# A fused attention and feed-forward block: another order of the token stage, weights of the tail loaded in the last attention steps, and two normalisations on ScalarE

## The diff under test

The token stage gets another order of calls on all engines: the small constants are loaded ahead of the last two token groups, VectorE normalises the first group before it takes up the constants, each transposition of tokens moves ahead by about one group, GpSimd finds the roots of all token groups before it rotates keys, and the first queries are rotated on VectorE. The second unit's projection moves from the token stage to attention step 0, and the turning of its queries from step 0 to step 3. The tail's buffers are laid over other buffers than before (the list of buffers is left out below). Eight of the twelve blocks of gate and up weights are loaded, two per step, in steps 38 to 41 of the last pair; three of their conversions and the first two splits of attended values are put in its last six steps. TensorE starts the first attended chunk with two exponentials outstanding. The two normalisations of the first chunk move from VectorE to ScalarE, with a small shift operation on VectorE.

```diff
...
+        if p == 0 and k == 0:
+            found = [("project", 1)]
+        elif p == 0 and k == 3:
+            found = [("turn_query", 1)]
+        return found
...
-            for g in range(2, 4):
-                sp.dma_start(x_in[:, 4 * g:4 * g + 4], x_v[g]).then_inc(s[f"x_in{g}"], 16)
             sp.dma_start(wscale[:, 0:C], kv_norm_w.partition_broadcast(P)).then_inc(s["const_in"], 16)
             for half_ in range(2):
                 sp.dma_start(wcol[half_ * C:(half_ + 1) * C, :],
                              kv_norm_w.rearrange("(p a) -> p a", a=1)).then_inc(s["const_in"], 16)
+            for g in range(2, 4):
+                sp.dma_start(x_in[:, 4 * g:4 * g + 4], x_v[g]).then_inc(s[f"x_in{g}"], 16)
...
+            def load_gate_up(t):
+                w, n = (wq_gate, wq_up)[t // HT], t // 2
+                rows = min(P, HID - t % HT * P)
+                sp.dma_start(w_int[0:rows, n % 4, t % 2 * D:(t % 2 + 1) * D],
+                             w[t % HT * P:t % HT * P + rows, :]).then_inc(s[f"wint_in{n % 4}"], 16)
...
+                    elif p == PAIRS - 1 and STEPS - 10 <= k < STEPS - 6:
+                        if k == STEPS - 10:
+                            sp.wait_ge(s["projected"], PAIRS * UNITS)
+                            sp.wait_ge(s["q_lo_ok"], PAIRS * UNITS)
+                            sp.wait_ge(s["roped"], PAIRS * UNITS)
+                        for t in range(2):
+                            load_gate_up(2 * (k - (STEPS - 10)) + t)
+            sp.wait_ge(s["gmapped"], PAIRS + 1)
+            sp.wait_ge(s["wflt_ok"], 1)
+            load_gate_up(8)
+            load_gate_up(9)
+            load_scales()
+            sp.wait_ge(s["wflt_ok"], 2)
+            load_gate_up(10)
+            load_gate_up(11)
             sp.wait_ge(s["exped"], PAIRS * STEPS)
             sp.wait_ge(s["maxed"], PAIRS * STEPS)
-            sp.wait_ge(s["q_lo_ok"], PAIRS * UNITS)
-            sp.wait_ge(s["roped"], PAIRS * UNITS)
-            sp.wait_ge(s["gmap_ok"], PAIRS)
-            sp.wait_ge(s["w_split"], PAIRS)
...
+            sp.dma_start(x_res[:, :, :], x_v[0]).then_inc(s["xres_in"], 16)
+            sp.dma_start(sdown[:, :], s_down.partition_broadcast(P)).then_inc(s["scales_in"], 16)
+            n = 12
...
             token_roots(2)
-            latent_roots(0)
-            rope_keys(0, chained)
             token_roots(3)
-            latent_roots(1)
-            rope_keys(1, chained)
-            latent_roots(2)
-            rope_group(0, small_tile(0), 1, chained)
-            pool.wait_ge(s["roped"], 1)
-            rope_keys(2, chained)
-            latent_roots(3)
-            rope_keys(3, chained)
-            rope_group(1, small_tile(1), 2, chained)
+            for g in range(4):
+                rope_keys(g, chained)
+                latent_roots(g)
...
             turn_x(0)
+            turn_x(1)
             latents(0)
-            turn_x(1)
             turn_latents(0)
             latents(1)
             turn_x(2)
             turn_latents(1)
             turn_keys(0)
             latents(2)
+            turn_x(3)
             pe.wait_ge(s["w_split"], 1)
             project(0)
             turn_latents(2)
             turn_keys(1)
-            turn_x(3)
             latents(3)
             pe.wait_ge(s["roped"], 1)
             turn_query(0)
+            turn_latents(3)
             turn_keys(2)
-            turn_latents(3)
+            pe.wait_ge(s["k_lo_ok"], 3)
             pe.wait_ge(s["q_lo_ok"], 1)
-            project(1)
-            pe.wait_ge(s["k_lo_ok"], 3)
             score(0)
             pe.wait_ge(s["xT_lo_ok"], 4)
             score(1)
-            reader = [("qn_ok", 2)]
+            reader = [("q_lo_ok", 1)]
...
-                    if not before and g >= LAG:
+                    if not before and LAG <= g < PAIRS * STEPS - 1:
                         add_values(g - LAG)
...
-            pe.wait_ge(s["exped"], PAIRS * STEPS)
-            pe.wait_ge(s["maxed"], PAIRS * STEPS)
+            pe.wait_ge(s["exped"], PAIRS * STEPS - 2)
...
             def between_first(q):
-                if 1 <= q <= LAG:
+                if q <= LAG:
                     add_values(PAIRS * STEPS + q - 1 - LAG)
+                if q == 1:
+                    pe.wait_ge(s["exped"], PAIRS * STEPS)
                 if 1 <= q <= 6:
                     turn_gate_up(q - 1)
...
-            for n in range(6, 9):
+            for n in range(6, 8):
                 turn_down(n)
             def first_tokens(q):
+                if q == 1:
+                    turn_down(8)
...
             normalise_tokens(0)
             high_x(0)
             normalise_tokens(1)
+            high_x(1)
             take_turned_latents(0)
-            high_x(1)
+            normalise_tokens(2)
             take_latents(0)
-            normalise_tokens(2)
             take_turned_latents(1)
             high_x(2)
             take_latents(1)
+            normalise_tokens(3)
             high_keys(0)
             high_values(0)
             take_turned_latents(2)
+            high_x(3)
             take_queries(0, 1)
-            normalise_tokens(3)
             take_latents(2)
             high_keys(1)
             high_values(1)
-            high_x(3)
             take_turned_latents(3)
             high_queries(0, 1)
             high_keys(2)
+            take_latents(3)
             high_values(2)
-            take_latents(3)
-            take_queries(1, 2)
             exponentials(0)
...
+                    if p == PAIRS - 1 and STEPS - 6 <= k < STEPS - 4:
+                        act.wait_ge(s["projected"], PAIRS * UNITS)
+                        high_out(k - (STEPS - 6), out_T[:, k - (STEPS - 6), 0:512], 1)
...
+            def normalise(n, src, done):
+                act.wait_ge(s["lshift_ok"], n + 1)
+                for t in range(4):
+                    m = act.activation(z[:, t, :], src[:, t, :], ACT.Identity, bias=lshift[:, t:t + 1], scale=lrstd[:, t:t + 1])
+                m.then_inc(s[done], 1)
             high_outs(1, range(2))
-            for n in range(6, 9):
+            for n in range(6, 8):
                 high_down(n)
-            high_outs(1, range(2, PAIRS))
+            normalise(0, scores[:, 1].rearrange("p (t d) -> p t d", d=D), "z1_ok")
+            high_outs(1, range(2, 4))
+            high_down(8)
+            high_outs(1, range(4, 6))
+            normalise(1, y1, "z_ready")
+            high_outs(1, range(6, PAIRS))
             high_tokens(0)
             take_attended(1)
...
+            token_shifts(0)
+            token_variances(1, link)
             dve.wait_ge(s["const_in"], 48)
             dve.wait_ge(s["ones_ok"], 4)
             dve.tensor_scalar(wscale[:, :], wscale[:, :], SCALE, None, ALU.mult).then_inc(s["wscale_ok"], 1)
-            token_shifts(0)
-            token_variances(1, link)
             dve.wait_ge(s["wscale_ok"], 1)
             take_absorbed(1)
             token_shifts(1)
             low_x(0)
             token_variances(2, link)
+            low_x(1)
             token_shifts(2)
-            low_x(1)
+            token_variances(3, link)
             latent_squares(0, link)
-            token_variances(3, link)
             token_shifts(3)
             scale_keys(0)
             low_x(2)
             low_keys(0)
             low_values(0)
             scale_keys(1)
+            low_x(3)
+            dve.wait_ge(s["qn_ok"], 1)
+            dve.wait_ge(s["table_in"], 32)
+            two = slice(small_tile(0), NT - small_tile(0), NT - 1 - 2 * small_tile(0))
+            cos = cos_sb[:, two, None, :].to_broadcast([P, 2, 2, ROPE // 2])
+            sin = sin_sb[:, two, None, :].to_broadcast([P, 2, 2, ROPE // 2])
+            even, odd = qn[:, 0, :, :, C:P:2], qn[:, 0, :, :, C + 1:P:2]
+            dve.tensor_tensor(rope_d[:, 0], even, cos, ALU.mult)
+            dve.tensor_tensor(rope_d[:, 1], odd, sin, ALU.mult)
+            dve.tensor_tensor(rope_d[:, 2], even, sin, ALU.mult)
+            link(dve.tensor_tensor(rope_d[:, 3], odd, cos, ALU.mult))
+            dve.tensor_tensor(even, rope_d[:, 0], rope_d[:, 1], ALU.subtract)
+            dve.tensor_tensor(odd, rope_d[:, 2], rope_d[:, 3], ALU.add).then_inc(s["roped"], 1)
             latent_squares(2, link)
             low_keys(1)
             low_values(1)
-            scale_keys(2)
-            low_x(3)
...
             low_queries(0, 1)
+            scale_keys(2)
             low_keys(2)
-            low_values(2)
-            latent_squares(3, link)
             dve.wait_ge(s["ident_ok"], 6)
             maxima(0)
+            latent_squares(3, link)
+            low_values(2)
+            maxima(1)
             scale_keys(3)
...
+                    if p == PAIRS - 1 and STEPS - 5 <= k < STEPS - 2:
+                        to_float(k - (STEPS - 5))
+                    if p == PAIRS - 1 and k >= STEPS - 2:
+                        low_out(k - (STEPS - 2))
```

(119 more changed lines are left out.)

## The computation

```python
x = x + layernorm(attention(layernorm(x)))       # x: 1 x 2048 x 256, f32
x = x + layernorm(ffn(layernorm(x)))

def attention(x):                                # 16 heads, latent width 64, rope 64, value 128
    q_nope, q_pe = split(x @ wq.T);  q_pe = rope(q_pe)
    kv_lat, k_pe = split(x @ wkv_a.T);  k_pe = rope(k_pe)
    kv = rmsnorm(kv_lat) * kv_norm_w
    scores = ((q_nope @ wkv_b_nope) @ kv.T + q_pe @ k_pe.T) * SCALE    # causal
    out = (softmax(scores) @ kv) @ wkv_b_value
    return out @ wo.T

def ffn(x):                                      # hidden 704; integer weights, zero point 128
    return lin(silu(lin(x, gate)) * lin(x, up), down)
```

## The kernel as it stood

| what | value |
|---|---|
| time, median of 3 runs (lowest to highest) | 1051.47 us (1051.33 to 1053.66) |
| the profiled execution: time, span | 1048.37 us, 1046.5 us |
| busy: PE, DVE, ACT, POOL | 976.8, 876.4, 804.6, 585.4 us |

### Profiler output for the unedited kernel

One profiled execution on the slowest core, in us unless ns is written; L12 is line 12 of the kernel. 1 busy time (PEld: TensorE's weight loads), 2 busy tenths in 40 slices (PEclk: granted clock), 3 DMA queues, 4 the chain that ended last, 5 costly groups with the idle time before them and its releaser, 6 DMA issues.

```text
span 1046.5 us, 28067 instructions
## 1 busy us (share of the span) xinstructions
PE 976.8 (93%) x10846; PEld 841.7 (80%) x10846; DVE 876.4 (84%) x1647; ACT 804.6 (77%) x1246; POOL 585.4 (56%) x974
## 2 busy tenths in 40 slices
PE   3779999999999999999999999999999977999997
PEld 2579878898889888988988898889888855787775
DVE  4489989998999899989998998999899976656674
ACT  3479889999999889989989999999999954333321
POOL 3546655566556556655565566566556764456522
PEclk9789999999999999999999999999999989999998
DMA  5059989999999999989989998999899972000100
GB/s 124 1 113 218 191 154 187 197 196 178 191 203 180 189 189 200 192 179 204 194 175 184 197 206 170 201 201 176 182 174 203 197 174 72 1 23 19 40 21 20
DMA packets 594193, 159.98 MB, mean 153 GB/s; under 512 B 580880, under 2 KB 593808, under 8 KB 594064
## 3 DMA queue, kind: packets, MB, share of 16 engines
q1 hardware_dynamic: 594064, 158.23, 79.2%
HBM read 13.47 MB, written 2.10 MB: 15 GB/s over the span
## 4 chain that ended last, share of the span: by engine, by line
PE 62%; DVE 23%; POOL 6%; issue 3%; DMA 3%; ACT 2%; SPq 1%; POOLq 0%; DVEq 0%; ACTq 0%
PE scores L734 9%; PE scores L736 8%; PE scores L735 8%; DVE prob L1371 7%; DVE scores L1363 6%; PE latent L760 5%; PE latent L762 4%; PE latent L761 4%; PE shared L641 4%; PE scores L641 3%; PE shared L642 3%; PE shared L643 3%; PE scores L642 2%; PE scores L643 2%; DVE negmax L1366 2%
## 5 line engine op out<-in xcount | busy, mean ns | idle before, releaser
L1371 DVE TENSOR_TENSOR prob<-prob 128x640 f16<-128x640 f32 (+7 forms) x384 | 375.9, 979 | 0.7 <-ACT prob L1002 0.7
L1065 ACT ACTIVATE prob<-scores,negmax 128x640 f32<-128x640 f32 (+7 forms) x384 | 330.7, 861 | 25.2 <-DVE negmax L1366 14.2
L1002 ACT ACTIVATE prob<-prob 128x640 f16<-128x640 f32 (+7 forms) x384 | 310.3, 808 | 26.9 <-DMA probT<-prob 1.5
L734 PE MATMUL scores<-kT_hi,q_hi 128*128 128x512 f32 (+2 forms) x688 | 272.3, 396 | 0.1
L1363 DVE CUSTOM_DVE_ANT_0 scores<-scores,mask 128x640 f32<-128x640 f32 (+7 forms) x256 | 219.6, 858 | 48.0 <-PE scores L736 47.8
L760 PE MATMUL latent<-v_hi,probT 128*128 128x65 f16 x2176 | 243.1, 197 | 5.5 <-ACT raw_out L1002 3.4
L760 PEld LDWEIGHTS latent<-v_hi,probT 128*128 128x128 f16 x2176 | 196.6, 97 | 55.1 <-issue 31.8
L736 PE MATMUL scores<-kT_hi,q_lo 128*128 128x512 f32 (+2 forms) x688 | 240.3, 349 | 0.0
L761 PE MATMUL latent<-v_lo,probT 128*128 128x64 f16 x2176 | 239.6, 192 | 0.0
L735 PE MATMUL scores<-kT_lo,q_hi 128*128 128x512 f32 (+2 forms) x688 | 239.1, 348 | 0.0
L762 PE MATMUL latent<-v_hi,probT 128*128 128x65 f16 x2176 | 238.2, 193 | 0.0
(11 more groups left out here) (193 smaller groups left out, 1813.2 us busy)
## 6 DMA issues: line engine op xcount, KB each, us to landing
probT<-prob SPq DMA_TRANSPOSE x384, 3.7
out_T<-L_attn_x SPq DMA_DIRECT2D x4, 512.0 KB, 5.3
wqn<-L_attn_wq SPq DMA_DIRECT2D x8, 256.0 KB, 3.8
wo_sb<-L_attn_wo SPq DMA_DIRECT2D x16, 128.0 KB, 2.7
x_res<-L_attn_x SPq DMA_DIRECT2D x4, 512.0 KB, 4.0
out<-result SPq DMA_DIRECT2D x8, 256.0 KB, 2.1
wqr<-L_attn_wq SPq DMA_DIRECT2D x16, 64.0 KB, 2.9
w_int<-L_ffn_wq_down SPq DMA_DIRECT2D x2, 352.0 KB, 4.1
```

The costliest lines, as they stand in the source:

```text
L734: pe.matmul(dst, qh, kh, start=True, stop=False)
L1002: return act.activation(dst, src, ACT.Copy, **kw)
L1065: act.activation(prob[:, g % PROB_SLOTS, 0:w], scores[:, g % SCORE_SLOTS, st["first"]:st["first"] + w], ACT.Exp, bias=negmax[:, r, part:pa ...
L1371: dve.tensor_tensor(split_of(g, 1), prob[:, g % PROB_SLOTS, 0:w], split_of(g, 0), ALU.subtract)\
```

## Expected

The prediction took waits, not any engine's throughput, to set the pace where the change acts. It summed 4 + 6 + 4 + 5 + 2.5 - 2 = 19.5 us off, giving 1032 us, range 1024 to 1042.

## Timing with the edit

Faster: a run takes 1.4% less time than it did.

The changed kernel takes 1037.12 us (median of 4 runs, 1035.98 to 1038.60) against 1052.12 us before (4 runs, 1051.33 to 1053.66): ratio 0.9856, 95% interval 0.9839 to 0.9874, so 15.0 us off. The profiled execution took 1038.60 us with a span of 1036.8 us; the traces differ by 9.7 us of span, the medians by 15.0. The profiled execution of the kernel before, 1048.37 us, lies 3.8 us under its median, and that of the changed kernel 1.5 us above its own, which makes up the difference.

What follows compares the result with a forecast made beforehand.

Steps and rivals of the forecast that it cites:

- TensorE's work is not the limit where the change acts: Before the first scores: waits, not throughput, set the pace; TensorE works 25.0 of 38.9 us, no other engine over 20.3.
- The wait for constants: Token stage: VectorE's first normalisation waits until 13.10 us though its root is ready at about 8.7; moving the wait saves 4 us.
- The other orders: Token stage: earlier root and normalisation of the last group, overlapping each other and the chain of latents; 6 us off, not 10.
- the second unit's queries: First attention steps: TensorE idles 5.27 us for the second unit's rotated queries; having these at step 3 saves 4 us.
- The tail gives 5 us for weights and splits made ahead: Tail: TensorE works 6.7 of 10.3 us around the first weights' load; converted weights and two early splits save 5 us.
- less 2: Cost of 1 MB of loads in a full DMA stage and some 3 us of work in the last steps: 2 us back.
- The normalisations on ScalarE: First chunk: two normalisations take 1.90 and 5.23 us on VectorE, four tiles 2.08 on ScalarE; 2.5 us off with handovers.
- The loads may hold up the transposes: Slower case: loads delay transposes by 5.5 us, pipeline restarts late, new orders only exchange waits; about 1056 us; chance of slower 0.03.
- the tail's terms: Tail: 5 us off for weights and splits, 2.5 us off for normalisations, 2 us back for added loads and work.

## Looking back

### Why the prediction was right in its direction and range, and which terms were mis-sized

The main cause of the 15.0 us is that waits in the token stage went, so that the steady attention stage starts sooner and hands that lead on to the end: with the new token stage alone the kernel took 1042.71 us against 1052.71, 10.0 us less. The new tail alone took 1046.33 us, 6.4 us less. The two add up to 16.4, the whole within the intervals. A step's lead, below, is by how much its maximum starts sooner than in the trace of the kernel before.

- *TensorE's work is not the limit where the change acts.* It held: TensorE's busy time is 976.6 us after and 976.8 before.
- *The wait for constants gives 4 us.* Too small: the constants loaded ahead and taken up later, with nothing else, gave 5.6 us (1044.98 us against 1050.62; interval 3.8 to 8.7). The trace of that kernel starts the first transposition 4.3 us sooner (10.94 for 15.23) and the first scores 5.5 us sooner (46.65 for 52.20). The other 1.2 us arose between the two.
- *The other orders give 6 us, and the second unit's queries 4 us more.* This is the step that failed most: of these 10 us some 4 arrived (10.0 less 5.6, a difference of two medians with wide intervals; the traces say 1.8 to 4.1, from leads of 7.3 to 9.5 us at step 12 with the new orders and 5.5 with the constants alone). They were indeed won at first, for the lead is 12.5 us at step 5. But the second unit's queries were counted as a wait that goes, and it only moved: step 6 needs them, and waits until 57.76 us, behind a copy on ScalarE, a rotation on GpSimd and the two halves on ScalarE and VectorE. The lead falls to 9.4 us there. With the second unit's projection put back ahead of the first scores the time was 1037.11 us, no less, and step 6 started at 57.77: there VectorE, with the maxima and low halves of the steps ahead, worked without a break from 49.16 us until it had made the low half of these queries. VectorE's own work ahead of step 6, which the prediction left out, held it there.
- *A term that the prediction had not at all:* the granted clock behind that gap of TensorE (1.36 us idle, four transpositions, 1.41 us idle). In the changed kernel it was 0.50 from 58 to 64 us, and from step 6 to step 12 the lead fell by 2.2 us; with the token stage alone, behind the same gap, it was 0.50, 0.87 and 1.00 in the three stretches of 2 us, and the lead fell by 0.7; with all of the change but the two normalisations, which were back on VectorE, behind a gap of 0.90 and 1.41 us, it was 1.00 throughout, and the lead fell by 0.2. So the gap costs up to some 2 us beyond its own length, in some executions and not in others. The Trainium skill (TensorE: Matmul & The Clock Gate, section What's actually happening) has the clock depend on how busy the engine has been recently, and says that the number of matmuls at the low clock at a kernel's start varies from run to run. The traces here agree that it varies, and show it in mid-kernel too.
- *The tail gives 5 us for weights and splits made ahead, less 2.* By the traces near enough: from the last maximum to the copy of the attended chunk 25.7 us pass for 30.1, and the work put into the last two steps took 1.5 us back, so 3 us. The tail alone measured 6.4 us (interval 4.0 to 8.2), and the rest is not traced directly. Two other traces of the old tail, with the token stage alone and with the constants alone, spent 31.3 and 33.3 us on that stretch, with the clock at half behind one and behind both of its waits for weights, where four of the new tail spent 25.3 to 25.7. The new tail has one such wait, and paid for it in the clock in one of the four, at 25.3 us all the same; this fits, but how often the old tail pays is not shown.
- *The normalisations on ScalarE give 2.5 us.* They gave nothing: with both put back on VectorE the kernel took 1037.46 us, and from one attended chunk's copy to the next 21.67 us passed, with ScalarE 21.76. The operations did become shorter, the second from 5.23 to 2.08 us, the first not (1.94 for 1.90). Most of that went into the small shift ahead of each, 1.13 and 1.24 us on VectorE; the prediction, with 7.13 us on VectorE, twice 2.08 on ScalarE and 2.5 won, allowed some 0.5 us for all handovers. The 0.9 us left had to beat the next chunk's product, which waits for splits from ScalarE and GpSimd: ScalarE now makes the seventh high half behind its normalisation (882.60), GpSimd the low half at 883.20, and TensorE goes on at 884.53. The same shift on the same number of elements took 0.15 us in the token stage of before, where GpSimd was idle; here GpSimd was splitting beside it, and the first shift (871.40 and 1.13) ended 0.03 us behind that split (871.24 and 1.26). The Trainium skill (SBUF — State Buffer, section SBUF: two separate sides) has VectorE and GpSimd lock each other out of a shared pair of ports for a whole instruction where the VectorE operation runs in a two-port mode or has two inputs in SBUF, and ScalarE not. The shift, which has two inputs in SBUF, the 5.23 us beside a busy GpSimd and the 2.08 us on ScalarE agree with that.
- *The loads may hold up the transposes.* They did not: the lead stays at 6.6 us from step 360 to step 381, and the eight loads are issued in steps 374 to 377. (The 1056 us given for this case is about 1 us less than its own terms, 1051.5 and 5.5.)

So the direction and the range came out, 4.5 us short of the 19.5 counted. That the tail's terms, 5.5 us in all, lie near its 6.4 is in part luck, as the normalisations gave none of their 2.5 us.

One thing stays open. Both traced executions of the kernel before took 1048.4 and 1048.5 us, its other executions 1047.5 to 1054.6 with medians of 1050.6 to 1052.7; so the traces account for 9.7 us of the 15.0, and the old kernel's usual extra time was not caught in a trace. Its longer executions had a lower mean granted clock (0.981 or 0.982 in eleven of the twelve over 1051 us, 0.984 in the traced ones), which points to the clock behind gaps such as those of the old tail, but does not show it.

### What to carry to other kernels

A wait that is moved is not a wait that is gone: before crediting a later place for it, follow the queues of all the engines that feed it up to the first consumer that must have it. A faster operation is worth what the engine waiting for it next has nothing else to wait for, less what has to be made ahead of it. A short gap of TensorE in a dense stage may cost nearly as much again in clock (2.2 us behind 2.8 us here), so several traces of one program are needed before a difference of 2 us is put down to the code.

### What the runs showed of the hardware that was not expected

Behind the same gap, two idle stretches of about 1.4 us with four transpositions between them, TensorE ran on at a granted clock of 0.50 for 6 us in one execution, and in another at 0.50, 0.87 and 1.00 in three stretches of 2 us. Behind a single idle stretch of 2.56 us in the tail the clock stayed full in two executions and fell to half in two others. And a shift of 128x4 elements on VectorE took 1.13 to 1.24 us beside GpSimd, eight times the 0.15 us that it took with GpSimd idle.
